# A Flamingo block on one core: the expert stage with all four batches sorted into slot tiles

**Profile.** The page is one execution under the profiler, slowest core; times in us unless marked ns, Lnnn a source line. Parts: engine busy times, 40 slices in busy tenths (PEclk is TensorE's granted clock), DMA queues, the critical chain, the costliest instruction groups (busy, mean ns, idle before and its releaser), DMA issues.

```text
span 1183.9 us, 22867 instructions
## 1 busy us (share of the span) xinstructions
PE 1115.0 (94%) x8087; PEld 750.4 (63%) x8087; DVE 1020.2 (86%) x1751; ACT 650.1 (55%) x1223; POOL 639.7 (54%) x593
## 2 busy tenths in 40 slices
PE   4899999999999999999999999998769999999997
PEld 3555555655655565455555656664439999999886
DVE  6699999899899989989999998878777887875797
ACT  4554556655556665455576554544356767764421
POOL 5334566344356534535654454217838877887750
PEclk9999999999999999999999999998989999999999
DMA  6100100000010000000000004001354655756212
GB/s 173 37 10 11 37 24 15 10 10 11 18 30 24 14 10 10 12 24 23 24 14 10 10 10 152 10 10 37 118 193 143 233 187 187 242 191 225 72 37 71
DMA packets 67128, 79.33 MB, mean 67 GB/s; under 512 B 10936, under 2 KB 60480, under 8 KB 67008
## 3 DMA queue, kind: packets, MB, share of 16 engines
q1 hardware_dynamic: 64688, 71.47, 18.8%
q0 software_dynamic: 2304, 6.29, 1.6%
q10 hardware_dynamic: 16, 0.00, 0.0%
HBM read 64.65 MB, written 13.11 MB: 66 GB/s over the span
## 4 chain that ended last, share of the span: by engine, by line
PE 71%; DVE 13%; POOL 6%; issue 5%; ACT 2%; DMA 2%; SPq 1%; POOLq 0%; DVEq 0%; ACTq 0%
PE pv L1543 14%; PE sc L1529 13%; PE kv L1474 5%; PE kv L1476 5%; PE kv L1475 5%; PE sc L1474 4%; PE sc L1476 4%; PE sc L1475 4%; PE tr L1515 3%; PE mi L1474 3%; PE mi L1475 3%; PE mi L1476 3%; DVE acc L1020 3%; POOL slots_x L642 2%; PE mi L1553 2%
## 5 line engine op out<-in xcount | busy, mean ns | idle before, releaser
L801 ACT ACTIVATE prob<-sc 128x1024 f32<-128x1024 f32 x256 | 249.4, 1029 | 216.9 <-PE sc L1529 210.4
L613 POOL TENSOR_TENSOR rot_s<-k_raw,sinb 128x256 f32<-128x256 f32 x128 | 109.3, 854 | 371.1 <-ACT k_raw L749 370.9
L1543 PE MATMUL pv<-prob,val 128*32 128x512 f32 x2048 | 245.7, 597 | 2.7 <-DVE recip L1039 1.5
L1529 PE MATMUL sc<-q_hid,big 64*128 64x512 f32 x1536 | 213.9, 410 | 14.6 <-ACT prob L801 10.1
L1005 DVE TENSOR_SCALAR prob<-prob 128x1024 f32<-128x1024 f32 x256 | 183.0, 728 | 45.3 <-ACT prob L801 41.9
L1529 PEld LDWEIGHTS sc<-q_hid,big 64*128 64x128 f32 x1536 | 135.2, 185 | 119.5 <-issue 73.0
L1020 DVE TENSOR_TENSOR acc<-acc,prob 128x1024 f32<-128x1024 f32 x128 | 196.0, 1553 | 0.0
L617 POOL TENSOR_TENSOR rot_c<-rot_c,rot_s 128x256 f32<-128x256 f32 x128 | 141.2, 1103 | 35.6 <-DVE rot_c L994 20.0
L1543 PEld LDWEIGHTS pv<-prob,val 128*32 128x32 f32 x2048 | 56.6, 109 | 112.0 <-issue 89.6
L1474 PE MATMUL kv<-big,acts 128*128 128x512 f32 x256 | 114.5, 447 | 7.1 <-DVE rot_c L994 5.8
L662 POOL TENSOR_TENSOR big<-val,big 128x512 fp32r<-128x512 f32 x72 | 93.1, 1301 | 28.6 <-ACT big L828 24.0
(11 more groups left out here) (250 smaller groups left out, 2506.2 us busy)
## 6 DMA issues: line engine op xcount, KB each, us to landing
val<-in_L_ffn_w SPq DMA_DIRECT2D x18, 1024.0 KB, 5.5
prob<-in_L_ffn_w SPq DMA_DIRECT2D x18, 1024.0 KB, 7.4
rows<-in_ctx SPq DMA_DIRECT2D x32, 128.0 KB, 2.1
w_raw<-in_L_xattn_Wq SPq DMA_DIRECT2D x16, 256.0 KB, 2.6
w_raw<-in_L_xattn_Wo SPq DMA_DIRECT2D x64, 64.0 KB, 1.9
slots_x<-c_aff SPq DMA_DIRECT2D x1, 3840.0 KB, 12.8
rows<-slots_x SPq DMA_DIRECT2D x15, 256.0 KB, 8.1
slots_y<-acc SPq DMA_DIRECT2D x15, 256.0 KB, 2.1
```

The source lines that it names most:

```text
L613: g.tensor_tensor(rot_s[:].rearrange("p (h a c) -> p h a c", h=4, a=2), kh[:, :, ::-1, :], sinb[:, t].unsqueeze(1).to_broadcast([P, 4, 2, ...
L801: a.activation(prob[:, s % 2, i, :], sc[i][:], ACT.Exp, scale=DH ** -0.5).then_inc(exp_done[i], 1)
L1529: last = mm(sc[i][:, h * N:(h + 1) * N], kst[rows_h, u % 2, j, lk, t * P:(t + 1) * P], q_sp[rows_h, p % 2, lq, :], start=lk + lq == 0, sto ...
L1543: last = mm(pv[g * 32:(g + 1) * 32, :], val[:, u % 2, 2 * c + i, at:at + 32], prob[:, s % 2, i, h * N:(h + 1) * N], start=c == 0 and i == ...
```

**Timings so far.**

| what | value |
|---|---|
| median of three runs | 1189.33 us (1188.56 to 1189.46) |
| the profiled execution, time / span | 1185.64 us / 1183.9 us |
| mean granted TensorE clock | 0.993 |
| TensorE busy | 1115.0 us (94%) |
| VectorE busy | 1020.2 us (86%) |
| ScalarE busy | 650.1 us (55%) |
| GpSimd busy | 639.7 us (54%) |
| moved by DMA | 79.33 MB |

**Reference program.**

```python
x = x + tanh(g_xattn) * cross_attention(layernorm(x), ctx)          # x: (4, 512, 256)

def ffn(x, w1, b1, w2, b2, wr, br):                                 # E, D, H, K = 4, 256, 1024, 2
    logits = xf @ wr + br                                           # xf = layernorm(x), 2048 tokens
    topk_vals, topk_idx = top_k(logits, 2)
    gates = softmax(topk_vals)
    h = gelu(einsum('nd,edh->enh', xf, w1) + b1[:, None, :])
    y = einsum('enh,ehd->end', h, w2) + b2[:, None, :]
    c = einsum('eh,ehd->ed', gelu(b1), w2) + b2
    # y_sel, c_sel: the two chosen experts of each token
    return einsum('nk,nkd->nd', gates, y_sel - c_sel + c.sum(axis=0))

x = x + tanh(g_ffn) * ffn(layernorm(x), ...)
```

**Change tried.** All four batches are sorted, into 19 tiles of 256 rows. Nine of them can be filled before the last batch is through its attention; the last batch's rows are scattered later, into what is left open (`LATE_SCATTERS`). A row carries a record with its gates and its target in token order; each tile's results are multiplied by the gate and scattered by GpSimd to token order, and come back by plain loads. The normalised rows and the router's logits of a finished batch are made inside the loop. The low parts of the weights are shared by GpSimd and VectorE, the high parts of the hidden rows by ScalarE and VectorE. The constants come from loads of `w_2` of their own, summed by VectorE.

```diff
-    SLOT_TILES = (2 * EARLY * P) // TS + E - 1
-    JOBS = SLOT_TILES + E
+    TOKENS = B * N
+    JOBS = (2 * TOKENS) // TS + E - 1
+    FULL = (2 * EARLY * P) // TS - E + 1
+    OPEN = FULL + E
+    REC = D + 2 * E
...
+        POOL_LOWS = (0, 2, 3, 4, 6)
+        DVE_LOWS = (1, 5, 7)
+        ACT_HIGHS = (1, 2, 3, 5, 7)
+        LATE_SCATTERS = {6: (0, 3), 7: (3, 6), 8: (6, 8)}
...
             def load_slots(k):
+                if k == 0:
+                    for i in range(3):
+                        sp.wait_ge(scattered[i], 16 * 8)
+                if k == FULL:
+                    sp.wait_ge(late_scattered, 16 * 8)
                 wait(sp, s_tr, k - 1)
+                wait(sp, chosen, k - 1)
...
+            def load_last(i):
+                if i == 0:
+                    sp.wait_ge(y_done[0], 32 * ((JOBS + 1) // 2))
+                    sp.wait_ge(y_done[1], 32 * (JOBS // 2))
+                    sp.wait_ge(y_took, 2 * (B - 1))
+                for r in range(2):
+                    at = r * TOKENS + (B - 1) * N + i * P
+                    sp.dma_start((rows, more)[r][:, i, 0:D], ys_d[at:at + P, :]).then_inc(ld_z[i], 16)
...
+            def scatter_y(k):
+                pool.wait_ge(y_copied, k + 1)
+                for i in range(2):
+                    g.indirect_dma_start(ys_d[:], bass.IndirectOffsetOnAxis(ap=target[:, k % 4, i:i + 1], axis=0),
+                                         y_st[:, k % 2, i, :], None,
+                                         bounds_check=2 * TOKENS - 1, oob_is_err=False).then_inc(y_done[k % 2], 16)
...
             for job in range(1, JOBS):
-                for chunk in range(2 * 4):
+                for chunk in pool_lows(job):
                     w_low(job, chunk)
+                    if chunk == 2:
+                        for n in range(*LATE_SCATTERS.get(job, (0, 0))):
+                            scatter_late(n)
+                    if chunk == 4 and job > 1:
+                        scatter_y(job - 2)
-                    if SLOT_TILES < job and chunk == 3:
-                        for n in range(8):
-                            gather((job - SLOT_TILES - 1) * 8 + n)
+            scatter_y(JOBS - 2)
+            scatter_y(JOBS - 1)
...
# ScalarE, gelu(n)
+                h = hb[n % 4][:, 0:TS]
+                a.activation(h, h, ACT.Gelu, bias=b1k[:, n:n + 1]).then_inc(h_act, 1)
+                if m in ACT_HIGHS:
+                    act.wait_ge(h_act, n + 1)
+                    wait(act, y_mm, n - 3)
+                    a.activation(hid_sp[:, n % 4, 0, 0:TS], h, ACT.Identity, bias=ngbk[:, n:n + 1]).then_inc(h_higha, 1)
...
# VectorE
+            def loop_norm(b):
+                dve.wait_ge(g_rstd, b + 1)
+                dve.wait_ge(f_tr, 2 * b + 2)
+                for t in range(NT):
+                    v.tensor_scalar(more[:, t, 0:D], row_at(xacc, b * NT + t), f_mv4[:, t, 0:1], f_rs4[:, 1, t:t + 1],
                                     ALU.subtract, ALU.mult).then_inc(f_norm, 1)
...
+            def choose(k):
+                dve.wait_ge(ld_slot[k % 2], 16 * (k // 2 + 1))
+                meta = x_slots[:, k % 2, :, D:].rearrange("p i (w e) -> p i w e", e=E)
+                wants = mine[:, k, :].unsqueeze(1).unsqueeze(1).to_broadcast([P, 2, 2, E])
+                v.tensor_tensor(r_pick, meta, wants, ALU.mult).then_inc(chosen, 1)
+                dve.wait_ge(chosen, k + 1)
+                chain(v.tensor_reduce(sel[:, k % 4], r_pick, mybir.AxisListType.X, ALU.add))
+                chain(v.tensor_scalar(target[:, k % 4, :], sel[:, k % 4, :, 1], float(FAR), None, ALU.add))
...
+            def copy_slots(k):
+                dve.wait_ge(y_mm, (k + 1) * MT)
+                wait(dve, y_done[k % 2], 32 * (k // 2))
+                for i in range(2):
+                    last = v.tensor_scalar(y_st[:, k % 2, i], yb[k % 2][:, i * D:(i + 1) * D], sel[:, k % 4, i, 0:1], None,
+                                           ALU.mult)
+                last.then_inc(y_copied, 1)
...
+            def add_last(i):
+                dve.wait_ge(ld_z[i], 16 * 2)
+                row = xacc[:, EARLY + i, :]
+                for r in range(2):
+                    wait(dve, z_took, 2 * i + r)
+                    v.tensor_tensor(row, row, (rows, more)[r][:, i, 0:D], ALU.add).then_inc(z_took, 1)
...
# VectorE, main loop of the expert stage
+                if m == 2 and job:
+                    copy_slots(job - 1)
                 if job + 1 < JOBS and m == 3:
                     slots_low(job + 1)
+                if m == 4 and job + 1 < JOBS:
+                    choose(job + 1)
+                if job + 1 < JOBS:
+                    for chunk in dve_lows(job + 1):
+                        if m == min(chunk + 1, MT - 1):
+                            w_low(job + 1, chunk)
+                if 6 <= job < 14 and m in (0, 6):
+                    constant(2 * (job - 6) + m // 6)
...
+            copy_slots(JOBS - 1)
+            for i in range(NT):
+                add_last(i)
...
# TensorE, step of the attention
-                if last and R_TURN <= i < R_TURN + EH:
+                if i - X_TURN in (0, 1):
...
-                    x_turn(i - R_TURN)
+                    pe.wait_ge(f_lout, 2 * b + i - X_TURN + 1)
+                    pe.wait_ge(f_norm, b * NT + NT)
+                    x_turn(i - X_TURN, tr)
...
# TensorE, outputs(n): the four dense jobs are gone
-                for i in range(2 if e < 0 else NT):
+                for i in range(2):
```

More of the change, by code:

```diff
@@ L96, in flamingo_kernel @@
         k_rot = rot_c
-        rows = sb("rows", [4, D])
-        more = sb("more", [4, D])
+        rows = sb("rows", [4, REC])
+        more = sb("more", [4, REC])
         x_slots = rows[:].rearrange("p (b i) d -> p b i d", b=2)
@@ L268, in flamingo_kernel @@
         y_copied = sem("y_copied")
-        y_stored = [sem("y_stored0"), sem("y_stored1")]
-        gathered = [sem(f"gathered{i}") for i in range(4)]
+        y_done = [sem("y_done0"), sem("y_done1")]
+        ld_y = [sem(f"ld_y{i}") for i in range(3)]
+        ld_z = [sem(f"ld_z{i}") for i in range(NT)]
         gbk_done = sem("gbk_done")
+        ngbk_done = sem("ngbk_done")
+        cs_mm = sem("cs_mm")
         cs_out = sem("cs_out")
         y_took = sem("y_took")
+        z_took = sem("z_took")
         ld_b2 = sem("ld_b2")
+        ld_c = [sem("ld_c0"), sem("ld_c1")]
+        c_took = sem("c_took")
+        chosen = sem("chosen")
+        late_scattered = sem("late_scattered")
+        rec_out = sem("rec_out")
+        g_eps = sem("g_eps")
+        g_rstd = sem("g_rstd")
         f_ldw = [[sem(f"f_ldw{i}{h}") for h in range(2)] for i in range(2)]
@@ L548, in _ @@
             load_weights(2)
[L550 to L554, removed]
+            sp.wait_ge(c_ready, B * ST)
+            sp.dma_start(b2_rows, b_2[:]).then_inc(ld_b2, 16)
+            load_constant(0)
+            load_constant(1)
+            for k in range(JOBS):
+                if k and k + 2 < JOBS:
                     load_weights(k + 2)
-                if k + 2 < SLOT_TILES:
+                if k + 2 < JOBS:
                     load_slots(k + 2)
[L558 to L563, removed]
+                if 6 <= k < 13:
+                    load_constant(2 * (k - 5))
+                    load_constant(2 * (k - 5) + 1)
+            for n in range(2 * (B - 1)):
+                load_tokens(n)
+            for b in range(B - 1):
+                sp.wait_ge(y_took, 2 * b + 2)
+                sp.dma_start(out[b].rearrange("(a p) d -> p a d", p=P), xacc[:, b * NT:(b + 1) * NT, :]).then_inc(stored, 16)
             for i in range(NT):
-                sp.wait_ge(y_out, (E - 1) * NT + i + 1)
+                load_last(i)
+            for i in range(NT):
+                sp.wait_ge(z_took, 2 * i + 2)
                 sp.dma_start(out[B - 1][i * P:(i + 1) * P, :], xacc[:, EARLY + i, :]).then_inc(stored, 16)
@@ L663, in w_low @@
                                       w_of(job, half, 0)[:, cols].bitcast(F32), ALU.subtract)
-                if c == 3:
-                    low.then_inc(w_ready[half], 1)
+                if chunk == max(n for n in pool_lows(job) if n // 4 == half):
+                    low.then_inc(w_lowp[half], 1)
             def before():
@@ L695, in step @@
                 make = not (last and u == UNITS - 1)
-                if last and R_RANK + 3 <= i < R_RANK + 7:
+                if last and SCATTER <= i < 3 * STEPS:
                     for n in range(2):
-                        scatter((i - R_RANK - 3) * 2 + n)
+                        scatter((i - SCATTER) * 2 + n)
                 if make:
@@ L889, in step @@
                     a.activation(f_tmp[:, 0:EARLY, :], f_logit[:, 0:EARLY, :], ACT.Exp).then_inc(f_exp, 1)
-                if last and u == UNITS - 1 and PIECE <= s < PIECE + PIECES:
-                    piece_round(s - PIECE)
+                if last and u == UNITS - 1 and s in PIECE_AT:
+                    piece_round(PIECE_AT.index(s))
```

(168 more changed lines are left out.)

673 lines of the change are left out of this document (338 added, 335 removed).

**Effect.** The edit hardly moved the run time (-0.31%).

The kernel with the change takes 1186.31 us, the median of nine runs (1182.77 to 1189.57), against 1189.45 us before: a ratio of 0.9969 (95% interval 0.9956 to 0.9982), so 0.3% less. The forecast was 1147 us.

The account below looks back on a forecast made before the run. The prediction took TensorE to bound the expert stage before and after: -57 + 9 + 3 + 3 + 4 = -38 us, taken as -42 for earlier routing, from 1189.45 us to 1147 us, range 1130 to 1168.

Parts of the forecast that it names:

- a tile's pace: Expert stage: a tile stays at TensorE's pace, 12.6 us plus 0.2 us for less slack, +4 us for 19 tiles.
- The failed step: VectorE's work per tile: minus five high parts, plus three low parts of weights, the choosing and the constants, about 10.5 us.
- The rival named in the forecast: Expert stage: ScalarE and VectorE hand hidden steps on too late, 15.5 us a tile, about 1198 us; chance of slower 0.04.
- +3 us for the normalised rows and the router's logits: Attention loop: logits inside it add work for one dummy batch and normalise twelve row tiles twice, +3 us.
- -4 us won at the end of the attention: End of the attention: earlier routing may win back some microseconds of waiting, moving the sum from -38 to -42 us.
- Four tiles did replace 107.8 us of dense jobs: End of the expert stage: four tiles at 12.6 us, 50 us, replace four dense jobs of 107.8 us, -57 us.
- The tail: Kernel's end: last results copied, scattered, loaded, added and stored in turn, some 13 us against 4, so +9 us.
- The stall of 3 us for the late scatters: Expert stage: late scatters end during tile 7, tile 9 is loaded only then, a probable stall of +3 us.

**Why the prediction was wrong.**

**The main cause.** The forecast took a tile's pace to stay TensorE's, 12.8 us with 0.2 us for less slack. It measured 14.3 us, set by VectorE, whose instructions with two inputs in SBUF were held up while GpSimd computed: 18 distances x 1.5 us = 27 of the 39 us between 1147 and 1186. The failed step is the price of VectorE's new work, "three low parts of weights, the choosing and the constants, about 10.5 us" in all: two ordinary tiles of the changed kernel show 27.5 us, 13.8 us each. (The low parts are what is left of the weights after their rounding to high parts; the choosing picks a tile's gates and targets from its rows; the constants are a running sum in SBUF.) The instructions were priced as if VectorE were alone. A low part of weights, with two inputs in SBUF, takes 0.68 us beside an idle GpSimd and up to 2.48 us beside a busy one; the mean over the stage was 1.20 us. With GpSimd's own low parts cut to an eighth and every instruction of VectorE left in place, the kernel took 1157.15 us, 29 us less than the changed kernel, and a tile 12.5 us. In a window of 40 us of that run an ordinary tile took 12.0 us, VectorE was busy for 10.3 us of each, and TensorE was busy without a gap. So the 10.5 us would have been right without the holding; what they left out is that GpSimd holds VectorE up. That run also takes most of GpSimd's own work away, but this work was not the limit: TensorE had not waited for it, and with all eight low parts on GpSimd and the constants' sum in PSUM a tile took 12.5 us too, in a window in which GpSimd was busy for 38.56 of 40 us. So the 29 us are put down to the holding of VectorE.

The Trainium skill, page "SBUF — State Buffer", section "Who interferes with whom", states it so: "A DVE instruction with two SBUF inputs contends with a GpSimd instruction that reads SBUF". The trace agrees, 0.68 against up to 2.48 us; and the low part of the hidden rows, one of whose two tensors comes from PSUM, stays at 0.47 to 0.49 us in all 152 of its instructions.

Not all of the 27 us lie in the ordinary tiles. The four that carry the last batch's routing took 20.0, 17.6, 16.3 and 15.4 us, 18 us over four tiles of 12.8, and the forecast had no term for them. With GpSimd's low parts short they still took 17.5, 14.1, 13.7 and 12.1 us, some 9 us over four ordinary ones of that run. So about half of this excess comes with the routing itself, and the rest is the holding.

TensorE's clock took a smaller part. In the 40 us from 900, 980 and 1060 us the granted clock was 0.96, 0.91 and 0.96, and 1.00 (2.4 GHz) between and up to 1140 us: it fell to its lower level (1.2 GHz) for three short stretches, each beginning during or just after a wait of 1.8 to 3.1 us for a hidden row, while other waits of 1.8 us brought no fall. By these shares it cost at most 40 x (0.04 + 0.09 + 0.04) = 7 us, an estimate. With GpSimd's low parts short, and so with fewer waits, it was 1.00 over all tiles (914 to 1139 us).

**It could have been read before.** The trace of the kernel before has the same thing off TensorE's path. VectorE's adding of gathered rows, two inputs in SBUF, takes 1.0 us for a pair and here 6.60 us, for as long as GpSimd makes low parts (VectorE, then GpSimd; start us, length us):

```profile
1116.77 6.60 DVE L1405 SCALAR_TENSOR_TENSOR xacc<-rows,gate,xacc 128x256 f32<-128x256 f32 x2
...
1128.17 0.99 DVE L1405 SCALAR_TENSOR_TENSOR xacc<-more,gate,xacc 128x256 f32<-128x256 f32 x2
```
```profile
1116.56 5.05 POOL L662 TENSOR_TENSOR big<-val,big 128x512 fp32r<-128x512 f32 x4
1121.79 1.30 POOL L662 TENSOR_TENSOR big<-prob,big 128x512 fp32r<-128x512 f32 x1 [0.18 <-ACT big L828]
```

**The rival named in the forecast**, that ScalarE and VectorE hand each hidden step on too late and a tile takes 15.5 us (1198 us in all), came nearer than the forecast itself, and it was half right: TensorE did wait for VectorE's hidden rows. It didn't have the holding by GpSimd as the reason, and ScalarE was the wrong engine in it. Putting all high parts of the hidden rows back on VectorE made the kernel slower, 1202.4 us (one run), so ScalarE's copies relieved rather than delayed. The rival's loss of 55 us was reckoned from 12.6 us a tile; from the forecast's own 12.8 us it is 51 us, which gives the 1198.

**Moving the low parts back isn't the cure.** With all eight on GpSimd the kernel took 1243.95 us, since VectorE's constants then waited for up to five low parts in a row; with the constants' running sum in PSUM as well, 1192.82 us and the additions at 0.48 to 0.49 us each. These two kernels have the same instructions on each engine, and 51 us lie between them. So what had to be priced was which instructions of the two engines meet, and not only their count.

**The start of the stage.** The forecast had +3 us for the normalised rows and the router's logits, which are now made inside the attention loop, and -4 us won at the end of the attention. The first tile's result came 10.9 us later than before, so 12 of the 39 us are lost here. Against the trace before, the exponentials begin 3.1 us late (why is open), lose about 4, 5, 5 and 4 us in batches 0 to 3 at the steps where the rows are turned and the logits made, stand some 20 us late early in batch 3, and win back 13 us of that by the last one, where the routing now comes earlier: 7.3 us are left (871.8 to 879.1 us). The cost in the loop was the second term that was too small, some +17 instead of +3; the gain at the end was there, 13 instead of 4 us. The normalising and its wait for GpSimd are the smaller part of the cost: without them the last exponential came 2.2 us earlier (one run). Which of the turning, the logits and their hand-overs makes up the rest stays open. The last 3.6 us up to the first result fall where VectorE's last clamps and sums run beside GpSimd's splitting of the first weights (VectorE, then GpSimd):

```profile
877.86 4.54 DVE L1129 TENSOR_TENSOR acc<-acc,prob 128x1024 f32<-128x1024 f32 x2
882.33 4.51 DVE L1114 TENSOR_SCALAR prob<-prob 128x1024 f32<-128x1024 f32 x2
```
```profile
878.24 3.08 POOL L703 TENSOR_TENSOR big<-val,big 128x1024 fp32r<-128x1024 f32 x1 [6.98 <-ACT big L927]
881.27 2.25 POOL L673 TENSOR_TENSOR wo<-w_raw,wo 128x512 fp32r<-128x512 f32 x1
883.49 2.80 POOL L703 TENSOR_TENSOR big<-val,big 128x1024 fp32r<-128x1024 f32 x1
```

That this overlap costs those 3.6 us was read from the trace and not tried.

**What held.** Four tiles did replace 107.8 us of dense jobs: from the last tile's copy to the end it is now 14.1 us instead of 106.3. The tail was forecast at 13 us. The stall of 3 us for the late scatters did not come; the waits of TensorE show none.

The sum in the profiled spans: before, 901.7 + 14 x 12.6 + 106.3 = 1184; after, 912.6 + 18 x 14.3 + 14.1 = 1184. The 92 us from the end went into four more tiles (50 us), the slower pace of all (18 x 1.8 = 32 us) and the later start (11 us).

**What to carry to other kernels.**

Before work is moved to VectorE, look at what GpSimd does in the same microseconds: price an instruction with its tensors in SBUF by the longest such row in the trace, not the median, and leave room for several GpSimd instructions in a row. A running sum in PSUM was not held: with all low parts on GpSimd an addition took 0.49 us at most, against up to 8.17 us with the sum in SBUF. In the changed kernel a low part that nobody waited for yet, held for 2.45 us, stood in VectorE's order ahead of the hidden row that TensorE waited for; placing it behind that row suggests itself, and was not tried.

**What the runs showed of the hardware that I had not expected.**

- A held VectorE instruction did not get its turn between GpSimd's instructions: one addition of 0.48 us took up to 8.17 us with eight low parts a tile on GpSimd.
- Short instructions are held as well: the choosing on 16 columns took 0.16 us, or up to 1.00 us; with GpSimd's low parts cut to an eighth, 0.163 to 0.168 us in all 19 tiles, three of them wholly inside the instruction of an indirect scatter on GpSimd. Those scatters did not hold it.
- One input in SBUF is no safeguard: a normalising of 128x256 float32 with a single tensor input, from SBUF to SBUF, took 0.40 us alone and 6.40 us beside five low parts.
